# A graph network: the first dense pass beside the cell writes, and nodes renumbered in blocks of 128

**Profiler page.** One profiled execution on the slowest core, in us unless ns is written; L12 is line 12 of the kernel. 1 busy time (PEld: TensorE's weight loads), 2 busy tenths in 40 slices (PEclk: granted clock), 3 DMA queues, 4 the chain that ended last, 5 costly groups with the idle time before them and its releaser, 6 DMA issues. The chain is left out here.

```text
span 11527.9 us, 233818 instructions
## 1 busy us (share of the span) xinstructions
PE 7876.8 (68%) x80213; PEld 7270.4 (63%) x80213; DVE 5589.0 (48%) x10853; ACT 3357.7 (29%) x3448; POOL 6133.4 (53%) x5184
## 2 busy tenths in 40 slices
PE   1566666640000000999999999928999999999997
PEld 1455555540000000888888888818999999999997
DVE  4555555521000000444444444446777777777775
ACT  0000000000000000111111111106776767777775
POOL 4577777757777776888888888871001010010100
PEclk8677777755555555666666666659999999999998
DMA  3545454425100000555555555516777778878785
GB/s 92 96 136 137 137 137 136 135 54 29 8 0 0 0 0 6 59 56 56 56 57 56 56 56 56 53 37 223 253 253 238 235 237 270 275 259 268 260 271 194
DMA packets 1476881, 1423.17 MB, mean 123 GB/s; under 512 B 1253705, under 2 KB 1263201, under 8 KB 1475456
## 3 DMA queue, kind: packets, MB, share of 16 engines
q1 hardware_dynamic: 1131760, 1276.22, 38.7%
q0 software_dynamic: 344592, 138.92, 12.3%
HBM read 1129.10 MB, written 285.46 MB: 123 GB/s over the span
## 5 line engine op out<-in xcount | busy, mean ns | idle before, releaser
L1422 PE MATMUL ds_sums<-xp,ds_cnt 128*128 128x144 bf16 x54880 | 3465.7, 227 | 111.7 <-DVE ds_cnt L1663 46.5
L1422 PEld LDWEIGHTS ds_sums<-xp,ds_cnt 128*128 128x128 bf16 x54880 | 3447.6, 98 | 126.4 <-issue 106.7
L1372 ACT CAST ds_cnt<-ds_raw 128x3072 bf16<-128x3072 uint8 x980 | 2697.1, 2752 | 944.8 <-PE ds_sums L1422 890.4
L1858 POOL DMA_INDIRECT scat<-e_sums,e_sidx x1568 | 2434.3, 1552 | 509.5 <-issue 365.5
L1663 DVE CAST ds_cnt<-ds_raw 128x4096 bf16<-128x4096 uint8 x980 | 2250.9, 2297 | 868.2 <-PE ds_sums L1422 746.7
L1138 POOL DMA_INDIRECT adj<-cell_n,cell_at x1568 | 1605.3, 1024 | 532.4 <-issue 476.6
L1912 PE MATMUL e_p_l<-id_b,e_part 128*128 128x128 bf16 x1568 | 460.2, 299 | 2031.1 <-ACT e_part L1872 2031.1
L685 POOL DMA_INDIRECT p_rows<-tab_in,src_i x1568 | 1504.8, 960 | 568.4 <-issue 476.7
L1912 PEld LDWEIGHTS e_p_l<-id_b,e_part 128*128 128x128 bf16 x1568 | 244.8, 156 | 2032.0 <-issue 2031.2
L1984 DVE MEMSET e_attr<- 128x640 f32 x1 | 0.6, 592 | 1940.5 <-PEq L1147 1940.5
L1709 POOL DMA_DIRECT2D ds_more<-btab x60 | 69.3, 1154 | 1459.9 <-DVE ds_ring L1530 801.7
(11 more groups left out here) (357 smaller groups left out, 9616.1 us busy)
## 6 DMA issues: line engine op xcount, KB each, us to landing
ds_raw<-adj SPq DMA_DIRECT2D x980, 896.0 KB, 4.6
adj<-OUT SPq DMA_DIRECT2D x392, 448.0 KB
e_wrow<-tab_rank SPq DMA_DIRECT2D x1568, 40.5 KB
e_attr<-in_edge_attr_dram SPq DMA_DIRECT2D x195, 160.0 KB
p_rows<-tab_in,src_i POOLq DMA_INDIRECT x1568
emb_edge<-p_rows SPq DMA_DIRECT2D x392, 64.0 KB
adj<-cell_n,cell_at POOLq DMA_INDIRECT x1568, 2.1
e_es<-emb_edge SPq DMA_DIRECT2D x196, 128.0 KB
```

What stands on the lines that cost most here:

```text
L1372: nc.scalar.copy(cnt[:, n % 2, TD:TB, :], raw[:, n % ABUF, TD:TB, :]).then_inc(s_ca, 1)
L1422: ins = nc.tensor.matmul(sums[:, j, (k - 3 * j) * XW:(k - 3 * j + 1) * XW], cnt[:, n % 2, b, k * P:(k + 1) * P], xp[:, t * TB + b, :], sta ...
L1858: nc.gpsimd.indirect_dma_start(out=L["scat"][j][:, :], out_offset=bass.IndirectOffsetOnAxis(ap=sidx[:, s, j:j + 1], axis=0), in_=sums[:, s ...
```

**Timings so far.**

- median of 3 runs: 11532.26 us (11527.49 to 11548.81)
- the profiled execution: 11529.5 us, span 11527.9 us
- PE, PEld busy: 7876.8 us (68%), 7270.4 us (63%)
- DVE, ACT, POOL busy: 5589.0 us (48%), 3357.7 us (29%), 6133.4 us (53%)
- cell stores (L1138) x1568: 1605.3 us busy, 1024 ns each, 532.4 us idle before them
- DVE casts of tiles (L1663) x980: 2250.9 us, 2297 ns each
- ACT casts of tiles (L1372) x980: 2697.1 us, 2752 ns each
- cell stores, issue to landing: 2.1 us median, 39.9 us at most

**Computes.**

```python
def _graph_conv(x, src, dst, w_rel, w_root, b, num_nodes):      # third layer, twice
    agg = jax.ops.segment_sum(x[src], dst, num_segments=num_nodes)
    return agg @ w_rel + x @ w_root + b
...
ew = (row != col).astype(x.dtype)                               # fourth layer
deg = jax.ops.segment_sum(ew, row, num_segments=n)
dis = jnp.where(deg > 0, jax.lax.rsqrt(deg), 0.0)
w = -dis[row] * ew * dis[col]
def prop(h):
    return jax.ops.segment_sum(w[:, None] * h[row], col, num_segments=n)
tx0 = x; out = tx0 @ weight[0]
tx1 = prop(x); out = out + tx1 @ weight[1]
for k in range(2, weight.shape[0]):
    tx2 = 2.0 * prop(tx1) - tx0
    out = out + tx2 @ weight[k]
    tx0, tx1 = (tx1, tx2)
return out + bias
...
x = _layernorm(x + _L0_gnn_ref(x, edge_weight1, src, dst))      # edge softmax
x = _layernorm(x + _L1_gnn_ref(x, edge_index, edge_attr_40, edge_weight, node_type_119, node_vec, ...))
x = _layernorm(x + _L2_gnn_ref(x, edge_index, ...))             # third layer
x = _layernorm(x + _L3_gnn_ref(x, edge_index, ...))             # fourth layer
```

**Change tried.** Nodes are numbered in blocks of 128 consecutive ones (node n is in partition n % 128, block n // 128). As the edges are sorted by `dst`, a column group's cells are now complete once a stretch of the chunks is written. The stage `rest_of_cells` is dropped; its chunks, now 1312, are written in the dense stage, in 82 granules of 16 chunks, and the loads of a column group in pass 0 wait for the number of granules that it needs. Pass 0 goes through groups 2 to 13, then 0 and 1; its node steps come tile by tile in the first group of pass 1. In the setup the edge arrays are loaded first, the node rows X over ScalarE's queue, and five more steps of VectorE compute the new numbers.

```diff
@@ gnn
         rank_table(nc, L)
-        rest_of_cells(nc, L)
         edge_pass(nc, L, a)
...
-CELL_PARTS = (88, 24, CHUNKS - 262, 84, 66)
+CELL_PARTS = (88, 24, 0, 84, 60)
+AHEAD = sum(CELL_PARTS)
+GRAN = 16
+GRANS = (CHUNKS - AHEAD) // GRAN
+PASS0 = tuple(range(2, AG)) + (0, 1)
...
@@ setup
+            load_edges(ld)
...
-            for tile, name in ((X, "x"), (mult, "node_vec"), (z_i, "node_type_119")):
+            for tile, name in ((mult_r, "node_vec"), (z_r, "node_type_119")):
...
         @block.scalar
+            act.wait_ge(s_ms, 1)
+            act.dma_start(X[:, 0:WHOLE, :], a["x"][0:WHOLE * P, :].rearrange("(b p) d -> p b d", p=P)).then_inc(s_x, 16)
+            act.dma_start(X[0:PART, WHOLE, :], a["x"][WHOLE * P:N, :]).then_inc(s_x, 16)
...
@@ final_cells
+    for g in range(AG - 2):
+        bound = float(min((g + 1) * CB, NB - 2 * CB + BC) * P)
+        v(V.tensor_scalar(ahead[:, g, :], L["step_dst"][:], bound, None, ALU.is_lt))
+    reach = L["flags"][0:1, 0:AG - 2, 0]
+    v(V.tensor_reduce(reach, ahead, AX.X, ALU.add))
+    v(V.tensor_scalar(L["need"][:], reach, 1.0, None, ALU.max))
...
@@ dense_stage, loads (SyncE)
+            for i, g in enumerate(PASS0):
+                if 2 <= g < AG:
+                    granules = sp.value_load(L["need"][0:1, g - 2:g - 1], min_val=1, max_val=GRANS)
+                    sp.wait_ge(s_prog, granules)
+                else:
+                    sp.wait_ge(s_prog, -(-(min((g + 1) * AW, CHUNKS) - AHEAD) // GRAN))
+                for t in range(NT):
+                    n = i * NT + t
+                    if n >= ABUF:
+                        sp.wait_ge(s_cd, n + 1 - ABUF)
+                        sp.wait_ge(s_ca, n + 1 - ABUF)
+                    sp.dma_start(raw[:, n % ABUF, :, :], cells[:, g, t * TB:(t + 1) * TB, :]).then_inc(s_in[n % ABUF], 16)
...
@@ dense_stage, TensorE
+                    if q == 1 and g == 0:
+                        if t + 1 < NT:
+                            multiply0(t + 1)
+                        if t + 2 < NT:
+                            turn0(t + 2)
+                        pe.wait_ge(s_e0, t * E0_STEPS + E0_PARTS)
...
+            for i, g in enumerate(PASS0):
+                for t in range(NT):
+                    n = i * NT + t
+                    pe.wait_ge(s_cd, n + 1)
+                    pe.wait_ge(s_ca, n + 1)
+                    nc.tensor.nop(nofuse=True)
+                    tile(n, t, xps[0], 3 * i - 2 if i else None)
+            turn_runs(0)
+            turn_back(0)
+            turn0(0)
+            multiply0(0)
+            turn0(1)
...
@@ dense_stage, VectorE
+            def finish0(i):
...
+                dve.wait_ge(s_prod0, i + 1)
+                v(V.tensor_copy(xp[:, k, 0:D], y))
+                v(V.tensor_tensor(r, y, xp[:, k, 0:D], ALU.subtract))
+                v(V.tensor_copy(xp[:, k, D:2 * D], r))
+                v(V.tensor_tensor(xp[:, k, 2 * D:3 * D], r, xp[:, k, D:2 * D], ALU.subtract))
...
+                v(V.tensor_tensor(r, y, loops[:, k].rearrange("p (b o) -> p b o", o=1).to_broadcast([P, TB, D]), ALU.mult))
+                v(V.tensor_tensor(r, r, z, ALU.add))
...
+                v(V.tensor_tensor(T[:, k, :], r, X[:, k, :], ALU.add))
...
@@ dense_stage, GpSimd
+            def granule_done(i):
+                for h in range(2):
+                    pool.wait_ge(s_cell[2 * (i % 2) + h], 16 * (GRAN // 2) * (i // 2 + 1))
+                pool.sem_inc(s_prog, 1)
+
+            for i in range(GRANS):
+                for k in range(GRAN):
+                    c = AHEAD + i * GRAN + k
+                    nc.gpsimd.indirect_dma_start(
+                        out=late[:, :], out_offset=bass.IndirectOffsetOnAxis(ap=L["cell_at"][:, c:c + 1], axis=0),
+                        in_=L["cell_n"][:, c:c + 1], in_offset=None).then_inc(s_cell[2 * (i % 2) + k % 2], 16)
+                if i:
+                    granule_done(i - 1)
+            granule_done(GRANS - 1)
```

More of the change, by code:

```diff
@@ L113, in gnn @@
         cell_n = sb("cell_n", [P, CHUNKS], U8)
+        step_dst = sb("step_dst", [1, GRANS])
+        need = sb("need", [1, AG - 2], I32)
         cells_put = [ctx.enter_context(nc.semaphore(f"cells_put{i}")) for i in range(UG)]
@@ L179 @@
 ZW = NB * D // 4
-LAST_P = N // NB
-LAST_B = N - LAST_P * NB
+WHOLE = N // P
+PART = N - WHOLE * P
+CELL_PARTS = (88, 24, 0, 84, 60)
+AHEAD = sum(CELL_PARTS)
+GRAN = 16
+GRANS = (CHUNKS - AHEAD) // GRAN
+assert AHEAD + GRANS * GRAN == CHUNKS
+PASS0 = tuple(range(2, AG)) + (0, 1)
 def setup(nc, a, L):
@@ L216, in setup @@
         z_i = sb("z_i", [P, NB], I32)
+        z_r = sb("z_r", [NB, P], I32)
+        z_f = sb("z_f", [NB, P])
+        mult_r = sb("mult_r", [NB, P])
+        RD = sb("RD", [P, KT, P])
         EP = sb("EP", [P, NB, 2 * GE])
@@ L242, in setup @@
         s_z = sem("s_z")
+        s_x = sem("s_x")
+        s_zi = sem("s_zi")
         s_at = sem("s_at")
@@ L255, in ld @@
                 n[0] += 16
-                sp.dma_start(dst, src).then_inc(s_ld if "all" in done else s_nodes, 16)
-            sp.wait_ge(s_ms, 1)
-            for tile, name in ((X, "x"), (mult, "node_vec"), (z_i, "node_type_119")):
[L260 to L266, removed]
+                sp.dma_start(dst, src).then_inc(s_nodes if "loading" in done else s_ld, 16)
@@ new lines, in load_edges @@
+            def load_edges(ld):
+                with nc.allow_non_contiguous_dma(reason="one element per chunk"):
+                    for tile, name in ((s_i, "src"), (d_i, "dst"), (LG, "edge_weight1"), (DIST, "edge_weight")):
+                        v = a[name].rearrange("e o -> (e o)") if name == "edge_weight1" else a[name]
+                        ld(tile[:, 0:FT, :], v[0:FT * P * P].rearrange("(k q p) -> q k p", q=P, p=P))
+                        ld(tile[0:FR, FT, :], v[FT * P * P:FULL * P].rearrange("(q p) -> q p", p=P))
+                        ld(tile[FR:FR + 1, FT, 0:REST], v[FULL * P:E].rearrange("(q p) -> q p", q=1))
+                    before = a["dst"][0:FULL * P].rearrange("(c p) -> c p", p=P)[:, P - 1:P]
+                    after = a["dst"][0:FULL * P].rearrange("(c p) -> c p", p=P)[:, 0:1]
+                    ld(pl_i[1:P, 0:1], before[0:P - 1, :])
+                    ld(pl_i[:, 1:FT], before[P - 1:P * FT - 1, :].rearrange("(k q) o -> q (k o)", q=P))
+                    ld(pl_i[0:FR + 1, FT:FT + 1], before[P * FT - 1:P * FT + FR, :])
+                    ld(nf_i[:, 0:FT], after[1:P * FT + 1, :].rearrange("(k q) o -> q (k o)", q=P))
+                    ld(nf_i[0:FR - 1, FT:FT + 1], after[P * FT + 1:P * FT + FR, :])
+                    ld(nf_i[FR - 1:FR, FT:FT + 1], a["dst"][FULL * P:FULL * P + 1].rearrange("(q p) -> q p", q=1))
@@ L267, in _ @@
+            sp.wait_ge(s_ms, 1)
+            n[0] = 0
+            load_edges(ld)
+            done["edges"], n[0] = n[0], 0
+            done["loading"] = True
+            for tile, name in ((mult_r, "node_vec"), (z_r, "node_type_119")):
+                ld(tile[0:WHOLE, :], a[name][0:WHOLE * P].rearrange("(b p) -> b p", p=P))
+                ld(tile[WHOLE:NB, 0:PART], a[name][WHOLE * P:N].rearrange("(b p) -> b p", b=1))
             ld(emb[:], a["L1_gnn_emb"])
@@ L280, in _ @@
             ld(g("wc3")[:].rearrange("i (k o) -> i k o", k=4), a["L3_gnn_weight"].rearrange("k i o -> i k o"))
[L281 to L297, removed]
+            done["all"] = n[0]
             sp.wait_ge(s_tt, 1)
@@ L393, in _ @@
             V3.memset(col[5][:], 0.0).then_inc(s_tt, 1)
+            small(z_f[:], z_i[:], P, NB)
+            V3.memset(col[5][:], 0.0).then_inc(s_zi, 1)
+            small(mult_r[:], mult[:], P, NB)
             small(w1[:], g("w1T")[:], 2 * R, 2 * D)
@@ L441, in _ @@
             to_cols(Q, g("loc_ns")[:, 0:CHUNKS])
+            v(V3.tensor_scalar(Q[:], S[:], 1.0 / P, 0.5 / P - 0.5, ALU.mult, ALU.add))
+            v(V3.tensor_scalar(Q[:], Q[:], ROUND, None, ALU.add))
+            v(V3.tensor_scalar(Q[:], Q[:], -ROUND, None, ALU.add))
+            v(V3.tensor_scalar(S[:], S[:], float(NB), None, ALU.mult))
+            v(V3.scalar_tensor_tensor(out=S[:], in0=Q[:], scalar=1.0 - float(NB * P), in1=S[:], op0=ALU.mult, op1=ALU.add))
+            to_cols(S, g("src_i")[:])
             def per_chunk(t):
@@ L532, in _ @@
             to_row(run[0], rows[0])
+            v(V3.tensor_copy(g("step_dst")[:], rows[0][:, AHEAD:CHUNKS].rearrange("o (g c) -> o g c", c=GRAN)[:, :, 0]))
             v(V3.memset(rows[3], -1.0))
@@ L961, in _ @@
                 pool.wait_ge(s_put[s], 16 * RB * RSTEPS)
+E0_PARTS, E0_READ, E0_STEPS = 4, 6, 7
 class NodePhase:
@@ L1237 @@
 LAST_W = CB + 2
-STEPS_OF = (10, 19, 8, 8, 11)
+STEPS_OF = (0, 19, 8, 8, 11)
 LAGGED = AG - 2
@@ L1259, in sem @@
             return cleared(nc, c, f"ds_{nm}")
+        more0 = sb("more0", [P, 2, TB, D])
         raw = sb("raw", [P, ABUF, TB, AW], U8)
@@ L1295, in dense_stage @@
         s_out = sem("out_stored")
+        s_cell = [sem(f"late_cells{i}") for i in range(4)]
```

(217 more changed lines are left out.)

93 lines of the change are left out of this document (30 added, 63 removed).

**Outcome.** The edit saved 4.0% of the run time.

The changed kernel takes 11078.19 us (median, 11066.39 to 11096.12) against 11534.88 us of the kernel before on the same chip: a ratio of 0.9604, 95% interval 0.9587 to 0.9621, 457 us less. The span of the profiled execution fell from 11527.9 to 11064.8 us.

A forecast was written before the change was run, and what follows sets the result against it. GpSimd's cell stores were taken as the bound: 1663 us of stage plus a 732 us dense pass, 2395 us, become 2158 us, a gain of 237 us; the setup gives about 30 us. Forecast 11265 us, range 11150 to 11410.

The forecast's parts named there:

- The rate of the stores: Dense stage beside pass 0: 1312 stores x 1.273 us, 160 casts x 1.6 us, 1926 us; plus 15 us for waits.
- The stage that falls away: Stage of cell stores before the edge pass: 1306 stores of 1.273 us fall away, 1663 us.
- The tail: End of pass 0: group 13 begins about 20 us before the last store, groups 0 and 1 follow, 127 us.
- The exposed steps: Between passes 0 and 1: run sums, 13 stores, first reload about 45 us; pass 1's first group, tiles near 6.5 us, 45 more.
- The setup: Setup: node rows X go over another queue in parallel; less the renumbering's extra steps, about 30 us gained.
- The way to the other side: Dense stage: stores land late, each group of 16 waits for its predecessor; 10 us on 55 of 82 groups, 550 us: 11815 us.

**Why the prediction was right in its direction and too small.**

The main cause of the outcome is the overlap. With the same 1312 cell stores put back into a stage of their own, and all else of the change kept, the kernel took 11441.75 us, 364 us more than the changed kernel's 11078.19 us. The remaining 93 us of the 457 us come from two transfers that the renumbering recut, 131 us in the traces, less 38 us for the exposed steps between pass 0 and pass 1.

The prediction had the direction and the mechanism of the overlap right, and failed in its list of terms: the store of the output at the end had none (65 us), what follows the last cell store was put 40 us too long, and the load of the node rows was credited with 36 us too little and with the wrong reason.

- **The rate of the stores: right, the total partly by luck.** The prediction said that each of VectorE's casts costs GpSimd about 1.6 us, that some 160 casts fall beside the stores, and that the stores and their waits would take 1941 us; they took 1956 us. There were 181 casts, and 1956 - 1312 x 1.273 = 286 us over them is 1.58 us each; the casts left out of the count were made up in part by 15 us put down for waits, of which the trace shows none. With the casts of 11 of the 14 groups moved to ScalarE, 154 casts, the kernel took 10841.73 us, 236 us less, or 1.5 us per cast. The trace shows a store of 957 ns alone and 2061 ns beside tiles. The page SBUF — State Buffer of the Trainium skill, section "Who interferes with whom", says that GpSimd and VectorE in a two-port mode, which a copy or a cast can enter, exclude each other from the ports they share: whichever issues first holds them for its whole instruction, and the other is fully blocked. The traces agree that the casts hold up the stores, with these two numbers, by 1.6 us of a cast's 2.29 us; in which mode the casts ran no trace shows.
- **The stage that falls away: nearly right.** It was put at 1663 us from the single stores; the traces give 1677 us. The dense stage also began 27 us sooner after the edge pass began, which no term held; 21 of them are GpSimd's wait ahead of its first transfer there, 21.88 us instead of 43.23.
- **The tail: mis-sized.** The prediction let the last group of nodes (group 13) begin 20 us before the last store, and put three groups nearly whole behind the stores, 127 us. Group 13 began at 7902 us, 96 us before the last store ended at 7998 us: some 40 stores were still to come instead of 16, and beside the tiles each took about twice as long. Groups 13 and 0 fitted beside them. What followed the last store took 8085 - 7998 = 87 us, 40 us less than predicted. Of these 87 us, 31.5 passed before the loads of group 1 could be issued, at 8029.54 us, which no term held either; the overestimate of the rest hid it.
- **The exposed steps: about right.** The run sums and reload took 8118.9 - 8085 = 34 us for the predicted 45, and the tiles of the first group of pass 1 came every 6.4 us for the predicted 6.5.
- **The setup: right in kind, half the size.** The prediction gave 30 us to the load of the node rows over another queue in parallel; the setup became 65.7 us shorter. The queue wasn't the reason. With the load cut at partition 112, on the same queue, in the same order and with the old numbering, VectorE's wait fell from 104.40 to 25.76 us. The old load covered 127 partitions and ran at 25 GB/s, with 6.4% of 16 DMA engines' time in use.
- **The end: left out.** The prediction had no term for the store of the output. Both its parts, 1905.0 KB and 428.6 KB, covered 127 partitions; at 25 GB/s they were done 70 us after the last computation, and over 128 partitions 4 us remain. This gave 65 us, the largest single term that was missing, and without it the time would have been 11078 + 65 = 11143 us, still 7 us below the lower bound of 11150 us. The page DMA: Bandwidth & Descriptors of the Trainium skill, section "Why a DMA increments its semaphore by 16 and not by 1", says that a transfer uses the largest number of engines up to 16 that divides the slowest dimension of both its sides, and gives 127 partitions as one engine. The trace agrees: the store's packets took 6.0% of 16 engines' time, and the cut at 112, which 16 divides, brought the end down to 3.5 us.
- **The way to the other side: it didn't come.** The prediction feared that the stores land late beside the tile loads, and that each group of 16 waits for the one before. The gaps between the stores, 400.0 us in all, stayed at 0.30 us with and without tiles beside them, so no group of 16 held the next one up; only behind the very last store was there a long wait. The 39.9 us that the fear went by were also read wrongly: they belong to the last stores ahead of the old dense stage, and the DMA engines were not busy then, with one packet moved from 7782 to 7820 us.

Together: 83 us from the overlap and its tail, 36 us in the setup, 65 us at the end and 12 us in the stretches between, 196 us, are what lies between the 267 us of the prediction and the 463 us of the traces.

**What to carry to other kernels.**

Before pricing an overlap, look in the old trace for the same two instructions side by side, even a handful: a few stores beside casts gave the 1.6 us per cast that 1312 stores then showed (1.58 us). Then read every stretch whose addressing the change touches, the first loads and the last stores too: stores over 127 partitions cost 70 us at the end, and at the start the wait named only the load that landed last. A pair of engines of which one holds up the other is worth parting: with ScalarE doing the casts, the same overlap gained another 236 us.

**What was unexpected.**

- Behind the last cell store, issued at 7994.85 us, the chain of waits shows 34.64 us and names that store's transfer. The DMA queues don't bear this out. Their traffic from 7998 to 8034 us, in 40 slices of 0.9 us, and the packets:

```profile
GB/s 382 226 0 0 0 0 0 0 0 0 0 0 0 0 0 0 0 0 0 0 0 0 0 0 0 0 0 0 9 18 0 0 0 0 0 0 121 16 327 366
q14 instruction: 2, 0.02, 0.8%
q8 instruction: 2, 0.03, 0.3%
q0 software_dynamic: 160, 0.00, 0.3%
```

GpSimd's queue (q0) moved its last packets before 8002 us; then no queue moved anything until two packets of the instruction queues near 8024 us, and GpSimd signalled the last group of 16 stores at 8029.3 us. Such waits stand in the other kernels too: with the stores in a stage of their own the longest time from issue to landing was 37.7 us, at the end of that stage, and before the change 39.9 us, ahead of the dense stage. TensorE, too, stood for 20.7 us until 8021.4 us for nothing that the profile shows, though its tile had been cast by 8004.9 us. What holds the engines there the traces don't say, and it wasn't tried.

- TensorE stood still for 110 us between two groups with a granted clock of 0.50, the lower of its two levels (1.2 of 2.4 GHz), and had 0.95 on average from 7760 to 7810 us. The 756 matmuls of that stretch took 49.05 us; at the rate of the third row they would have taken 48.1 us, so by this estimate the gap cost the next group about 1 us. The rows, stretches of the changed kernel (us, PE busy, PEld, DVE, ACT, POOL, clock, DMA share, GB/s):

```profile
7640.00:7750.00 110.00, 0.00 (x0) 0.00 (x0) 0.00 (x0) 0.00 (x0) 83.46 (x88) 0.50 0.02 0
7760.00:7810.00 50.00, 49.05 (x756) 49.05 (x757) 32.18 (x18) 36.48 (x14) 43.29 (x23) 0.95 0.65 219
7905.00:7998.00 93.00, 92.99 (x1463) 92.83 (x1462) 62.86 (x33) 71.17 (x26) 80.61 (x40) 0.98 0.84 246
```
